# One graph layer on one core: the means read from PSUM, the last group added by quarters, and one quarter of a group in each sixth round fetched row by row by SyncE and ScalarE

## The diff under test

Six things are changed:

- In rounds 5, 11, ..., 95 (16 of them) GpSimd gathers three quarters of the round's first group. The 128 rows of the last quarter are fetched in the five rounds before, each by a transfer of its own of 512 bytes whose address is in a register: 64 by SyncE (8 at a time, twice in each of four rounds), 64 by ScalarE (4 in each of 16 groups, ahead of the relu). VectorE adds that group in two instructions.
- SyncE loads the edges and the receivers of two groups in one transfer each, and the four window bases of a round at once.
- In the table stage the subtraction of the mean (L1020) takes the means from PSUM, where a new copy places them; `base_all` in L1295 likewise.
- The last group is added and relued as three quarters and then one, and TensorE sums quarter by quarter.
- The last blocks of the output are interleaved step by step, and the last is stored by ScalarE.
- The loops of SyncE and ScalarE hold six rounds each, and the first load of early picks covers two of the 16 sets.

```diff
 # SyncE
+def fetch(t, par, batch):
+    if batch == 0 and past(t, 1):
+        sp.wait_ge(s_z, ((t - 1) * PERIOD + PERIOD - 1) * UNROLL + 1)
+        sp.sem_inc(s_gate_sp, 1)
+    numbers = numbers_of(mybir.EngineType.SP, t, batch * BATCH, BATCH)
+    for n in range(BATCH):
+        sp.dma_start(hand_row(batch * BATCH + n, par), row_at(numbers[n])
+                     ).then_inc(s_hand_rows[par], 16)
+def round_(i, t=None, par=None, j=None):
+    base = bases(i)
+    for u in range(UNROLL):
+        if u % PAIR == 0:
+            pair(i, u // PAIR)
+        window(i, u, base[u])
+        if t is not None and (j, u) in SP_SLOTS:
+            fetch(t, par, SP_SLOTS.index((j, u)))
+    if past(i, 3):
+        store(i - 3)
+SP_SLOTS = [(j, u) for j in range(1, PERIOD - 1) for u in (1, 3)]
...
 # both
+def numbers_of(engine, t, first, n):
+    _, numbers = nc.values_load_multi_w_load_instructions(
+        hand_numbers(t, first, n), [engine], min_val=0, max_val=(N - 1) * ROW_BYTES, ...)
+    return numbers
...
 # ScalarE
+ACT_SLOTS = [0] * UNROLL + [4] * (ACT_ROWS // 4)
 for u in range(groups):
     if not (last and u == groups - 1):
         columns(*after(i, u, 1))
+    if t is not None and j * UNROLL + u < len(ACT_SLOTS) and ACT_SLOTS[j * UNROLL + u]:
+        fetch(t, par, j * UNROLL + u)
...
-    relu(i, u)
+    if not (last and u == groups - 1):
+        relu(i, u)
...
 # GpSimd
-def step(i, u):
+def step(i, u, gathers=SUB):
...
-    for k in range(SUB):
+    for k in range(gathers):
         pool.indirect_dma_start(a_rows[:, u, k, :], None, table_a[:, :], ...)
...
+            step(s * EARLY + (n + 1) * PERIOD - 1, u, HAND_K if u == 0 else SUB)
...
 # VectorE, a group with a fetched quarter
+dve.tensor_tensor(msg[:, u % 2, 0:HAND_K, :]..., ps_pre[u % 2][:, 0:HAND_K * H],
+                  a_rows[:, u, 0:HAND_K, :]..., ALU.add)
+dve.wait_ge(s_hand_rows[0], handed * (P * 16))
+dve.tensor_tensor(msg[:, u % 2, HAND_K, :], ps_pre[u % 2][:, HAND_K * H:], hand_rows[:, 0, :],
+                  ALU.add).then_inc(s_z, 1)
...
 # VectorE, the means
+dve.tensor_copy(ps_mean[par], mean_all[:, bass.ds(first_block(c), CHUNK)]).then_inc(s_mean, 1)
...
 dve.tensor_tensor(centred[:, par, :, :], x_all[:, blocks, :],
-                  mean_all[:, blocks].unsqueeze(2).to_broadcast([P, CHUNK, H]), ALU.subtract
+                  ps_mean[par].unsqueeze(2).to_broadcast([P, CHUNK, H]), ALU.subtract
...
 # VectorE, the last group
+last_add(0, SUB - 1)
...
+last_add(SUB - 1, SUB)
...
+add_sums(ROUNDS - 1, LEFT - 1, base)
...
+dve.reciprocal(o_scale[:, :], o_dev[:, :]).then_inc(s_o_scale, 2)
+last_step(BLOCKS - 2, 0, total[:, 0, :])
+last_step(BLOCKS - 1, 1)
```

More of the change, by code:

```diff
@@ L37 @@
 WIN = 64
+FIRST = 2
 LEAD = 128
@@ L44 @@
 SHARED = 3
+PAIR = 2
+PERIOD = 6
+BATCH = 8
+HAND_K = SUB - 1
+ACT_ROWS = 64
 def past(value, n):
@@ L78, in build @@
     assert LEFT == 3 and WIDES * WIDE <= ALL_BLOCKS * P and AHEAD <= CHUNK
+    assert HANDS * PERIOD == ROUNDS - 2 and EARLY % PERIOD == 0 and SP_ROWS % BATCH == 0
     assert PER_GROUP * (UNROLL - 1) + LEAD + WIN <= 3 * P
@@ L190, in build @@
         ps_part = ps_hot[0][0:WIN, 2 * WIN:2 * WIN + 1]
+        ps_bases = ps_hot[1][:, 0:ID_ROWS]
+        ps_mean = [ps_turn[par][1][:, (CHUNK - 4) * P:(CHUNK - 4) * P + CHUNK] for par in range(2)]
         ps_first = ps_hot
@@ L230, in build @@
         s_gate_dve = sem("s_gate_dve")
-        s_edges = [sem(f"s_edges{u}") for u in range(UNROLL)]
+        s_gate_sp = sem("s_gate_sp")
+        s_gate_act = sem("s_gate_act")
+        s_edges = [sem(f"s_edges{h}") for h in range(UNROLL // PAIR)]
         s_b_win = [sem(f"s_b_win{u}") for u in range(UNROLL)]
@@ L312, in group_rows, with pair_rows, receivers_of, hand_row @@
             return edge_attr[bass.ds(start, GROUP), :].rearrange("(p k) f -> p (k f)", p=P)
[L314 to L318, removed]
+        def pair_rows(start):
+            return edge_attr[bass.ds(start, PAIR * GROUP), :].rearrange("(g p k) f -> p g (k f)", p=P, k=SUB)
+        def receivers_of(start, groups):
+            return dst[bass.ds(start, groups * GROUP)].rearrange("(o e) -> o e", o=1).to_broadcast([WIN, groups * GROUP])
         def x_block(b):
             return x_all[:, bass.ds(b, 1), :].rearrange("p o f -> p (o f)")
+        table_bytes = table_a[:, :].rearrange("n f -> (n f)").bitcast(U8)
+        def hand_row(p, par):
+            return hand_rows[p:p + 1, par, :].bitcast(U8)
+        def row_at(start):
+            return table_bytes[bass.ds(start, ROW_BYTES)].rearrange("(o f) -> o f", o=1)
+        def hand_numbers(t, first, n):
+            if isinstance(t, int):
+                return hand_picks[t:t + 1, first:first + n]
+            return bass.at_runtime_partition(hand_picks[0:1, first:first + n], t)
+        def numbers_of(engine, t, first, n):
+            _, numbers = nc.values_load_multi_w_load_instructions(
+                hand_numbers(t, first, n), [engine], min_val=0, max_val=(N - 1) * ROW_BYTES,
+                skip_runtime_bounds_check_because="src holds node numbers")
+            return numbers
         def before(i, u):
@@ new lines, in tail, with bases @@
+                def tail():
+                    g = (ROUNDS - 1) * UNROLL + PAIR
+                    sp.wait_ge(s_edge_turned, g - UNROLL + 1)
+                    sp.wait_ge(s_hot_cols, g - UNROLL + 1)
+                    sp.dma_start(edges[:, PAIR, :], group_rows(TAIL_START)).then_inc(s_edges[1], 16)
+                    sp.dma_start(dst_win[:, PAIR, :], receivers_of(TAIL_START, 1)).then_inc(s_dst_win[1], 16)
+                def bases(i):
+                    _, values = nc.values_load_multi_w_load_instructions(
+                        base_i[0:1, bass.ds(i * UNROLL, UNROLL)], [mybir.EngineType.SP], min_val=0, max_val=N - 1,
+                        skip_runtime_bounds_check_because="the least receiver of a group is a node")
+                    return values
@@ L423, in _, with store @@
[L423 to L434, removed]
+                def store(b):
+                    sp.wait_ge(s_out, b + 1)
+                    sp.dma_start(out[bass.ds(b * P, P), :], out_rows[:, 0, :]).then_inc(s_out_stored, 16)
@@ new lines, in round_, with rounds @@
+                def round_(i, t=None, par=None, j=None):
[8 more added lines that the diff above has]
+                        store(i - 3)
+                def rounds(s):
+                    for j in range(EARLY):
+                        n = j // PERIOD
+                        round_(s * EARLY + j, s * (EARLY // PERIOD) + n, 0, j % PERIOD)
+                    load_early(s)
@@ L448, in _ @@
+                SP_SLOTS = [(j, u) for j in range(1, PERIOD - 1) for u in (1, 3)]
+                assert len(SP_SLOTS) * BATCH == SP_ROWS
+                sp.wait_ge(s_zero, 1)
+                for par in range(2):
+                    sp.wait_ge(s_a_stored[par], (CHUNKS // 2) * 16)
+                sp.wait_ge(s_b_first, 1)
+                sp.wait_ge(s_hand_picks, 1)
+                rounds(0)
                 with sp.Fori(1, EARLY_GROUPS) as s:
-                    with sp.Fori(0, EARLY) as j:
-                        round_(s * EARLY + j)
@@ L451, in _ @@
-                    load_early(s)
+                    rounds(s)
                 round_(ROUNDS - 2)
+                base = bases(ROUNDS - 1)
+                pair(ROUNDS - 1, 0)
                 for u in range(LEFT):
-                    step(ROUNDS - 1, u)
-                for b in range(ROUNDS - 4, BLOCKS):
-                    rows = P if b < BLOCKS - 1 else LAST_ROWS
+                    if u == PAIR:
+                        tail()
+                    window(ROUNDS - 1, u, base[u])
+                for b in range(ROUNDS - 4, BLOCKS - 1):
@@ L457, in _ @@
                     sp.wait_ge(s_out, b + 1)
-                    sp.dma_start(out[b * P:b * P + rows, :], out_rows[0:rows, int(b == BLOCKS - 1), :]
-                                 ).then_inc(s_out_stored, 16)
+                    rows = out_rows if b < BLOCKS - 2 else total
+                    sp.dma_start(out[b * P:(b + 1) * P, :], rows[:, 0, :]).then_inc(s_out_stored, 16)
                 sp.wait_ge(s_b_stored, (ROUNDS - 1) * 16)
@@ L505, in _ @@
             pool.sem_inc(s_gate_pool, 1)
-            gather_early(0)
+            for s in range(FIRST):
+                gather_early(s)
             pool.wait_ge(s_early_picks, 16)
-            for s in range(1, EARLY_GROUPS):
+            for s in range(FIRST, EARLY_GROUPS):
                 gather_early(s)
@@ L526, in step, with rounds @@
                         ).then_inc(s_a_rows[u][k], 16)
[L528 to L538, removed]
+                def rounds(s):
+                    for n in range(EARLY // PERIOD):
+                        with pool.Fori(n * PERIOD, (n + 1) * PERIOD - 1) as j:
+                            for u in range(UNROLL):
+                                step(s * EARLY + j, u)
```

(114 more changed lines are left out.)

111 lines of the change are left out of this document (72 added, 39 removed).

## The program it belongs to

```python
h = relu(layernorm(x))                                   # no gamma, no beta
cat = concatenate((h[src], h[dst], edge_attr), axis=-1)  # 200000 x 384
msg = relu(cat @ W1 + b1)
aggr = segment_sum(msg, dst, num_segments=12500)
out = x + layernorm(aggr + h) * gamma + beta
```

## Where the time went without the edit

| | before |
|---|---|
| time, median of 3 runs (lowest to highest) | 1980.97 us (1980.12 to 1983.15) |
| the profiled execution, its own time | 1980.51 us |
| the profiled execution, its span | 1978.7 us |
| TensorE matmuls busy | 1574.5 us (80%) |
| GpSimd busy | 1486.1 us (75%) |
| VectorE busy | 1263.3 us (64%) |
| ScalarE busy | 644.1 us (33%) |
| GpSimd gathers of `a_rows`, L523 | 1500, from 91.3 us to 1964.4 us (the start of the last) |
| granted clock of TensorE, mean | 0.884 |

### Its profile

How to read it: one execution, slowest core, us unless ns; L and a number is a source line. 1 busy time by engine, 2 the same in 40 slices (tenths; PEclk the granted TensorE clock), 3 DMA queues, 4 the chain that set the end, 5 groups by cost and what they waited for, 6 DMA issues and landing times.

```text
span 1978.7 us, 50794 instructions
## 1 busy us (share of the span) xinstructions
PE 1574.5 (80%) x11881; PEld 1499.0 (76%) x11881; DVE 1263.3 (64%) x3422; ACT 644.1 (33%) x1506; POOL 1486.1 (75%) x1575
## 2 busy tenths in 40 slices
PE   5678888878878887888888788888777887877776
PEld 4578777777878777787877778878777787877776
DVE  7556666666666666766666676666566565656555
ACT  5423333323333332323333333333223232333223
POOL 7777777777777777777777777777777777777775
PEclk9888988889888887989888798888999889899988
DMA  9644545555465555545555554555555555555453
GB/s 257 194 143 135 172 141 162 154 148 167 135 169 146 157 157 145 168 133 169 148 156 157 144 168 137 166 156 156 153 143 153 150 149 153 157 147 150 146 157 87
DMA packets 244449, 305.83 MB, mean 155 GB/s; under 512 B 50892, under 2 KB 143540, under 8 KB 244420
## 3 DMA queue, kind: packets, MB, share of 16 engines
q1 hardware_dynamic: 168596, 192.06, 31.4%
q0 software_dynamic: 50048, 102.60, 21.3%
q10 hardware_dynamic: 25776, 10.86, 1.9%
HBM read 281.68 MB, written 23.64 MB: 154 GB/s over the span
## 4 chain that ended last, share of the span: by engine, by line
POOL 30%; issue 25%; DMA 15%; PE 14%; DVEq 7%; DVE 6%; POOLq 1%; ACT 1%; ACTq 0%
POOL a_rows L523 27%; DMA a_rows<-table_a,picks 15%; PE ps_pre L677 4%; DVEq L1225 4%; PE ps_pre L678 4%; POOL aggr L499 3%; PE ps_edge L664 2%; DVE onehot_cols L1203 2%; DVE msg L1221 1%; PE ps_sum L689 1%; PE ps_fin L689 1%; PE ps_sum L696 1%; DVE e_norm L1253 1%; DVEq L1218 1%; POOLq L530 0%
## 5 line engine op out<-in xcount | busy, mean ns | idle before, releaser
L523 POOL DMA_INDIRECT a_rows<-table_a,picks x1500 | 1417.2, 945 | 457.1 <-issue 417.5
L677 PE MATMUL ps_pre<-w_c,edge_cols 128*128 128x128 f32 x3128 | 684.1, 305 | 57.9 <-issue 57.4
L678 PE MATMUL ps_pre<-b_win,onehot_cols 128*128 128x128 f32 x3128 | 673.9, 301 | 0.0
L897 ACT ACTIVATE msg<-msg 128x512 f32<-128x512 f32 x391 | 246.3, 630 | 1167.4 <-DVE msg L1221 1145.7
L677 PEld LDWEIGHTS ps_pre<-w_c,edge_cols 128*128 128x128 f32 x3128 | 546.8, 219 | 73.2 <-issue 72.8
L1221 DVE TENSOR_TENSOR msg<-ps_pre,a_rows 128x512 f32<-128x512 f32 x391 | 269.9, 690 | 490.1 <-DMA a_rows<-table_a,picks 363.0
L678 PEld LDWEIGHTS ps_pre<-b_win,onehot_cols 128*128 128x128 f32 x3128 | 545.1, 218 | 0.0
L1203 DVE SCALAR_TENSOR_TENSOR onehot_cols<-space,base_all,ps_hot 64x512 f32<-64x512 int32 x391 | 437.6, 1119 | 0.0
L664 PE MATMUL ps_edge<-ident,edges 128*128 128x128 f32 x1564 | 265.3, 297 | 5.5 <-DMA edges<-in_edge_attr 5.5
L893 ACT ACTIVATE edge_cols<-ps_edge 128x512 f32<-128x512 f32 x391 | 227.3, 581 | 112.2 <-PE ps_edge L664 104.9
L689 PE MATMUL ps_sum<-onehot,msg 128*128 128x64 f32 x1568 | 217.2, 285 | 51.6 <-issue 40.2
(11 more groups left out here) (122 smaller groups left out, 1036.1 us busy)
## 6 DMA issues: line engine op xcount, KB each, us to landing
edges<-in_edge_attr SPq DMA_DIRECT2D x391, 256.0 KB
space<-in_dst SPq DMA_DIRECT2D x391, 128.0 KB
a_rows<-table_a,picks POOLq DMA_INDIRECT x1500
b_win<-table_b SPq DMA_DIRECT2D x391, 32.0 KB
out<-out_rows SPq DMA_DIRECT2D x97, 64.0 KB
table_b<-b_rows ACTq DMA_DIRECT2D x96, 64.0 KB
x_all<-in_x SPq DMA_DIRECT2D x13, 448.0 KB
table_a<-a_out SPq DMA_DIRECT2D x13, 448.0 KB, 3.9
```

What stands on the lines that cost most here:

```text
L523: pool.indirect_dma_start(a_rows[:, u, k, :], None, table_a[:, :], bass.IndirectOffsetOnAxis(ap=picks[:, u, k:k + 1], axis=0),).then_inc(s ...
L677: pe.matmul(to, edge_cols[:, u % 2, k * P:(k + 1) * P], w_c[:, :], start=True, stop=False)
L678: mm = pe.matmul(to, onehot_cols[:, u % 2, k * P:(k + 1) * P], b_win[:, u, :], start=False, stop=True)
L897: act.activation(msg[:, u % 2, :, :], msg[:, u % 2, :, :], ACT.Relu).then_inc(s_msg, 1)
```

## Timing with the edit

| | before | after |
|---|---|---|
| time, median of 5 runs (lowest to highest) | 1980.97 us (1980.12 to 1983.15) | 1951.41 us (1951.39 to 1952.20) |
| the profiled execution, its own time | 1980.51 us | 1951.42 us |
| the profiled execution, its span | 1978.7 us | 1949.5 us |
| start of the first and of the last gather of `a_rows` | 91.3 and 1964.4 us | 85.6 and 1938.6 us |
| granted clock of TensorE, mean | 0.884 | 0.899 |

What follows compares the result with a forecast made beforehand. GpSimd's gathers were taken to bound the kernel from its first microseconds to the last gather. Savings of 20.0, about 6 and about 2 us, together 28 us, less a microsecond for stalls, gave 1954 us, between 1948 and 1972 us.

Steps and rivals of the forecast that it cites:

- 16 x 1.25 = 20.0 us: Stretch of GpSimd's gathers: 16 gathers fewer, each worth 945 ns plus about 305 ns of issue, save 20.0 us.
- The microsecond that the forecast took off for small stalls: Whole kernel: a microsecond taken off the summed gain of 28 us for small stalls, giving 1954 us.
- The start: 6 us forecast: Early gathers during VectorE's mean subtraction: 64 x 106 ns = 6.8 us of excess, of which the new operand removes about 6.
- The end: 2 us forecast: After 1964.42 us, last group and last two blocks: quarters and interleaving should save about 2 us.
- ScalarE's four rows a group at 1.4 us: ScalarE ahead of the relu: four row issues, 1.4 us plus address loading, fit in 3.0 us of mean idle time.
- The rival, that the higher granted clock carries the gain: Rounds, all quarters gathered again: paired loads, shorter issue list and clock (0.899 against 0.884) keep 1951 to 1957 us; no chance given.
- the other side: ScalarE's fetching: over 1 us a row makes 256 groups about 0.5 us longer each, about 2080 us; slower given 8%.
- the forecast's measure for it: ScalarE, per group: slower if four fetched rows plus 1.65 us of its own work pass the group's 5 us.

## Review

### Why the prediction was right: gathers on GpSimd, one behind the other, from the start to the end

**The main cause.** The kernel's time is GpSimd's gathers in a row, and the change takes 16 of 1500 away. A gather takes 945 ns and 305 ns of issue, 1.25 us, before and after. The stretch from the first to the last gather of `a_rows` went from 1873.1 to 1853.0 us: 20.1 us, where 16 x 1.25 = 20.0 us had been forecast. With the 16 gathers put back and the rest of the change kept, the kernel took 1971.25 us instead of 1951.41 us. With 48 more left out, their rows missing from the result, it fell by another 58.8 us against the kernel without the transfers, 1.23 us each: nothing else was close behind. The microsecond that the forecast took off for small stalls does not show in that stretch.

**The start: 6 us forecast, 5.7 us by the traces; that the two are so near is in part luck.** The forecast took the excess of the early gathers' mean, 64 x 106 ns = 6.8 us, put all of it down to the subtraction of the mean on VectorE, and counted on most of it. In the trace of the kernel before, the subtractions of the means lengthen ten gathers, by 5.8 us in all, and the subtraction of the window bases one more, by 1.0 us. With the change both are gone, but the first early gather begins 1.0 us later (5.6 us instead of 4.6 us), behind the larger first load of early picks; with the small load the kernel took 1950.61 us, 0.8 us less. The forecast had neither the bases nor the load as a term, and the two cancel. With the means back in SBUF and nothing else undone the kernel took 1957.96 us, 6.5 us more; with the window bases alone back in SBUF 1952.99 us, 1.6 us more. The terms undone one by one do not add up to 5.7 us, since each run lays the gathers otherwise against the subtractions. A gather that began during a subtraction of two tensors in SBUF took 1.65 us; with one operand in PSUM it took 0.94 us, and the subtraction itself 1.08 us as before. The Trainium skill, GPSIMD Engine Reference, section 1, Specifications, says that GpSimd shares its interfaces to SBUF with VectorE, and names contention with VectorE instructions that have two SBUF inputs; the traces agree, 1.65 against 0.94 us.

**The end: 2 us forecast, 3.4 us measured; here the term was mis-sized.** The last group in one piece took 1952.91 us, so its quarters are worth 1.5 us: VectorE adds three quarters while the fourth is under way. The last two blocks one behind the other took 1952.19 us, 0.8 us, about the scatter of the runs. About 0.9 us more lies between the last VectorE instruction and the end (2.9 us before, 2.0 us after), where ScalarE's queue now stores the last block beside SyncE's. The issue of the last store ends 0.4 us behind VectorE in both traces (1976.27 against 1975.83 us, 1947.84 against 1947.47 us), so the 0.9 us lies behind the issue; that it comes of the second queue is a guess, and no run undid it.

**What was added costs next to nothing, at this dose.** The forecast put ScalarE's four rows a group at 1.4 us, beside 3.0 us of idle time before the relu; they take 1.43 us, and in a group near 1027 us of the trace the relu still waits 0.39 us for VectorE after them. Without the 2048 transfers the kernel took 1950.92 us, 0.5 us less. The rival, that the higher granted clock carries the gain, falls with the same run: its clock was 0.880 and its time the same.

**How near the other side was.** The forecast's way to a slower kernel asked for over 1 us a row on ScalarE. A row costs 0.35 to 0.37 us, yet the other side was only one doubling away, and the forecast's measure for it was too kind: it held ScalarE's work and issue, 1.65 us and the rows, against the 5 us of a group, and by it eight rows, 1.65 + 2.8 = 4.45 us, would still fit. With a second quarter fetched the same way, and 16 gathers fewer still, the kernel took 2081.76 us. With all 128 rows of one quarter on ScalarE, eight a group, it took 2061.68 us: the issue takes 2.8 us, the relu and ScalarE's copies start behind it, TensorE waits for them and then keeps ScalarE waiting before the next group (1.77 and 2.39 us in two groups of the trace), and these groups take 6.05 us where the gathers need under 5. With all 128 on SyncE it took 1996.85 us: the edges come late, and TensorE waits 307.7 us for them. Half of the rows on each engine stays inside the slack of both. The Trainium skill, DMA: Bandwidth & Descriptors, section Issuing engines are not separate DMA queues, says that issuing on several engines saves only the sequencers' time, usually small beside the transfer. Here that time was not small in what it did: it is 0.35 us a row of 512 bytes, and with eight rows a group, 2.8 us, on ScalarE the kernel was 110 us slower. How long the transfer of a row itself takes, no row here shows.

### What to carry to other kernels

Where one engine works without a gap from start to end, count its instructions: each one taken away is worth its pitch, here 1.25 us, and so is each microsecond by which one of them gets shorter or the first starts earlier; work saved on other engines in that stretch is worth nothing until that engine waits. Work handed to other engines is free only as long as each fits between two of its own deadlines. To compare the issue time of one slot with the mean wait that stands there is not enough: against 3.0 us on ScalarE 1.43 us was free and 2.8 us was not, since what comes behind the slot starts later and another engine waits for it. Try the double dose before trusting that the work is free. An instruction of VectorE with two operands in SBUF beside GpSimd's gathers is worth a look at the gathers' longest durations; a copy of the small operand to PSUM took the collision away.

### What the runs showed of the hardware that was not expected

- VectorE does not pay for the collision, GpSimd does: the subtraction takes 1.09 us beside a gather of 1.65 us, and 1.79 us beside one of 2.37 us. On VectorE's rows nothing can be seen of it.
- A lengthened gather gets almost nothing done until the subtraction is over. In the rows shown it ends 0.84 us behind the end of the subtraction of the means (20.64 against 19.80 us) and 0.81 us behind that of the window bases (78.27 against 77.46 us), not much less than the 0.94 us of a whole gather. All gathers that these subtractions lengthened in three traces, 25, began during a subtraction and ended 0.81 to 0.85 us behind it; the ones already under way when a subtraction began took their 0.94 us.
- TensorE's clock was higher in the run in which TensorE waited much less. With the first group of every round left out of the gathers TensorE was busy for 90% of the span, at a mean granted clock of 0.988, almost always the upper level of 2.4 GHz; in the changed kernel it was busy for 79% at 0.899. A share of 80% busy therefore overstates how near TensorE is to being the bound.
- A row of 512 bytes on ScalarE or SyncE is two packets, the row and one of 4 bytes: for 1024 rows on each engine, each queue carries 2048 packets more than in the run without the transfers (27922 against 25874 on ScalarE's), and half of all those packets are below 512 bytes (46461 against 44412 in all).
